# Four waits on TensorE's results ahead of the four gathers of a message group

### Which function is being tuned?

```python
row, col = (edge_index[0], edge_index[1])
message = jnp.concatenate([x[row], x[col], edge_feat], axis=1)
message = _mlp(message, W_msg, b_msg, g_msg, beta_msg)   # relu(h @ W + b), then a norm over all edges
agg = jax.ops.segment_sum(message, col, num_segments=node_feat.shape[0])
```

### What does the change do?

Each of the four gathers of group n now waits for one result of TensorE more, where the index allows it: the first for the edge sum of group n-3, the second for the edge product of group n+2, the third for the fold of group n-4, the fourth for the message product of group n itself. The wait for the addition of group n-4 stays.

```diff
-            first = (MT * i + k) * SUP
+            n = MT * i + k
+            first = n * SUP
             for t in range(SUP):
+                if t == 0 and n >= 3:
+                    g.wait_ge(s_mm.sem, s_mm.at(n - 3))
+                if t == 1:
+                    g.wait_ge(r_mm.sem, r_mm.at(min(n + 2, SV - 1)))
+                if t == 2 and n >= 4:
+                    g.wait_ge(f_mm.sem, f_mm.at(n - 4))
+                if t == 3:
+                    g.wait_ge(m_mm.sem, m_mm.at(n))
                 g.indirect_dma_start(gbuf[:, k % 4, t, :], None, a_tab[:, :],
                                      bass.IndirectOffsetOnAxis(ap=src_i[:, first + t:first + t + 1], axis=0)).then_inc(g_land[k % 4], 16)
```

### What does the profiler show before the change?

The page is one execution under the profiler, slowest core; times in us unless marked ns, Lnnn a source line. Parts: engine busy times, 40 slices in busy tenths (PEclk is TensorE's granted clock), DMA queues, the critical chain, the costliest instruction groups (busy, mean ns, idle before and its releaser), DMA issues. The chain is left out here.

```text
span 7432.4 us, 125949 instructions
## 1 busy us (share of the span) xinstructions
PE 5492.1 (74%) x34346; PEld 3590.9 (48%) x34346; DVE 4203.0 (57%) x13388; ACT 4476.3 (60%) x9586; POOL 3255.3 (44%) x3411
## 2 busy tenths in 40 slices
PE   5444446776667776777777677777777999999998
PEld 4111114444444444444444444444445677777777
DVE  6565654444444444444444444444446799999997
ACT  4555535555555555555555555555554699999997
POOL 4666645555555555555555555555554100000000
PEclk9555556656666666566655656666655799999998
DMA  5343322322232223222322232223221111111111
GB/s 192 99 103 98 101 61 71 89 73 72 72 90 72 73 72 91 71 74 72 91 72 72 73 90 74 71 74 89 72 75 61 47 70 70 70 56 68 70 70 72
DMA packets 315554, 586.27 MB, mean 79 GB/s; under 512 B 129522, under 2 KB 185858, under 8 KB 306546
## 3 DMA queue, kind: packets, MB, share of 16 engines
q1 hardware_dynamic: 202882, 324.53, 14.1%
q0 software_dynamic: 103344, 158.83, 10.5%
q10 hardware_dynamic: 8640, 94.84, 3.2%
HBM read 426.94 MB, written 150.87 MB: 78 GB/s over the span
## 5 line engine op out<-in xcount | busy, mean ns | idle before, releaser
L965 POOL DMA_INDIRECT gbuf<-a_tab,src_i x2688 | 2589.1, 963 | 2013.4 <-DVE pre L1065 1210.3
L1065 DVE TENSOR_TENSOR pre<-psum,gbuf 128x384 f32<-128x384 f32 x806 | 447.7, 555 | 2481.4 <-remote 1720.5
L1052 PE MATMUL psum<-rhs,lhs 128*128 128x96 f32 x6448 | 1381.3, 383 | 0.0
L1052 PEld LDWEIGHTS psum<-rhs,lhs 128*128 128x128 f32 x6448 | 1250.0, 288 | 1.8 <-issue 1.3
L1186 ACT ACTIVATE x_all<-psum 128x588 bf16<-128x588 f32 x630 | 419.6, 666 | 1357.3 <-remote 1028.2
L1096 PE MATMUL psum<-msg,oh 128*128 128x388 f32 x1612 | 1119.8, 795 | 0.0
L1881 PE MATMUL psum<-x_all 128*128 128x294 bf16 x5208 | 1058.9, 289 | 52.3 <-DVE x_all L1874 16.9
L1873 DVE TENSOR_SCALAR x_all<-x_all,dstrel 128x588 bf16<-128x588 f16 x2604 | 959.8, 369 | 88.6
L1173 PE MATMUL psum<-x_all 128*128 128x294 bf16 x1260 | 405.2, 422 | 681.3 <-DVE x_all L1162 429.6
L1106 ACT ACTIVATE x_all<-psum 32x97 f32<-32x97 f32 x3224 | 773.2, 240 | 28.7
L1890 ACT ACTIVATE nf<-psum 128x588 bf16<-128x588 f32 x1302 | 762.9, 747 | 8.3 <-PE psum L1881 7.5
(11 more groups left out here) (226 smaller groups left out, 7030.4 us busy)
## 6 DMA issues: line engine op xcount, KB each, us to landing
adj_tab<-x_all ACTq DMA_DIRECT2D x60, 1543.5 KB
gbuf<-a_tab,src_i POOLq DMA_INDIRECT x3224
x_all<-dst_row SPq DMA_DIRECT2D x806, 64.0 KB
x_all<-attr_parts SPq DMA_DIRECT2D x807, 36.0 KB
x_all<-attr_parts SPq DMA_DIRECT2D x403, 72.0 KB
x_all<-adj_tab SPq DMA_DIRECT2D x30, 945.0 KB
nf<-adj_tab SPq DMA_DIRECT2D x30, 882.0 KB
spilled<-gbuf SPq DMA_DIRECT2D x134, 192.0 KB
```

What stands on the lines that cost most here:

```text
L965: g.indirect_dma_start(gbuf[:, k % 4, t, :], None, a_tab[:, :], bass.IndirectOffsetOnAxis(ap=src_i[:, first + t:first + t + 1], axis=0)).t ...
L1052: ins = pe.matmul(ps_m(k)[:, t, :], lhs[:, k % 2, t * TILE:(t + 1) * TILE], rhs[:, k % 2, :], start=True, stop=True)
```

### What were the times without the change?

| what | value |
|---|---|
| time, median of 3 | 7427.5 us |
| profiled execution | 7434.14 us, span 7432.4 us |
| PE busy | 5492.1 us (74%) |
| DVE busy | 4203.0 us (57%) |
| ACT busy | 4476.3 us (60%) |
| POOL busy | 3255.3 us (44%) |
| mean granted TensorE clock | 0.679 of full speed |

### What did the forecast say?

The prediction took a loop of late rows, late addition and late gather-buffer release as the bound; with POOL's gathers setting most steps, 806 x (5.69 - 5.05) = 516 us saved gave 6910 us, range 6600 to 7500.

### Faster or slower?

The kernel now needs 1.6% more time.

The kernel became slower: 7532.91 us (median of 8 runs) against 7416.55 us, a ratio of 1.0156 with a 95% interval of 1.0141 to 1.0171. The profiled execution after spans 7533.3 us, 100.9 us more than before. All of it lies in the message loop: from its first addition of gathered rows to its last the trace counts 4687.1 us, against 4581.2 us before (1056.1 to 5637.3).

What follows compares the result with a forecast made beforehand.

Steps and rivals of the forecast that it cites:

- the rows land late: Message loop: gathered rows land late, so the addition and the gather buffer's release are late; a group's addition comes some 20 us later.
- a slow landing behind a backlog: POOL's gathers: issued up to four groups ahead, they queue up; with nothing queued before, landing takes at most 3.9 us.
- The wait that the profile called remote: Addition on DVE: its 1498 us of waiting for something remote was taken as waiting on rows that had not landed.
- the added path had two steps to spare: From message product to addition ready: about 1.25 + 3.9 + 0.56 = 5.7 us, against two steps of 4.65 us, or 9.3 us.
- POOL's own 5.0 us of gathers: Message loop after the change: POOL's four gathers of 1.25 us each, 5.0 us, would set most steps.
- 3.9 us for the landing: Landing of a group's last gather: at most 3.9 us, read from the very first group, with nothing queued before it.
- 5.05 us: Message loop: predicted time of a step after the change, against 5.69 us before.
- the 516 us of gain: Message loop: predicted saving, 806 x (5.69 - 5.05) = 516 us.
- gathers which run far ahead cost the kernel something: POOL's gathers: running far ahead makes rows land late; tying POOL to PE would save 516 us without removing work.
- a landing that stays near 8 us: Message loop: 5.9 us a step, or 6.2 with wake-ups, about 7760 us; chance of slower by over 0.5% 0.28.

### Why was the prediction wrong?

**That the rows land late was misread.** The prediction took the 20 us between a group's last gather and its addition for a slow landing behind a backlog, which the waits would remove. The DMA packets show the last gather landing 2.24 us after its issue begins, before the change as after it. The 20 us were lead: rows lay ready for 14.1 us in the median group. The wait that the profile called remote was not one for rows. In the case that the prediction read, the addition that began at 3030.48 us had its rows since 3011.3 us; what it waited for was the signal of a message product whose matmuls were recorded as done at 3022.72 us, and this signal is in the trace at 3030.46 us.
**That the added path had two steps to spare was wrong; this is the step that failed.** The prediction allowed the fourth gather, its landing and the addition 5.7 us after the product, and set two steps, 9.3 us, against them, so that they would cost nothing and POOL's own 5.0 us of gathers would set the step. The 5.7 us came out, 5.73 us in the median group from the product's end to the addition's end, but with luck: up to the start of the last gather it took 2.26 us (median), and from there to the addition 2.67 us, where the sum had 1.25 us for the issue and 3.9 us for the landing. In one group of the trace after, 2.59 us went by from the product's end at 3019.80 us until its signal was in the trace. The two steps were not to spare. In VectorE's program the one-hots (tables of 0 and 1) that TensorE needs one step later, for a side job of the loop, the early counts, stand behind the addition, and TensorE waited 1.15 us for them, until 3027.15 us. The ends of that product and of the second one after it lie 12.18 us apart, 6.09 us a step (5.82 us on average), where the prediction's sum had 5.05 us. This link is not the only one, as the waits cost 2.6 to 2.8% without it too (below). Nor did POOL set the step: it sat idle ahead of its gathers for 1786.7 of 4000 us. So the 516 us of gain did not come, and the kernel lost 116 us.

**The main cause of the slowdown** is that all gathers of a group now end in the step of the group's own message product, so that the landing of the last one lies in TensorE's loop instead of ahead of it. The number that shows it: with only the wait on the fourth gather, for the group's own product, the kernel took 7390.59 us against 7285.61 us of the kernel before (1.013); with the same single wait for the product one group earlier it took 6935.22 us against 7288.96 us (0.9519), and the additions that start within 1 us of their landing fell from 96% to 32%. Moving all four waits one group earlier gave 0.9671; leaving out the fourth alone, so that the first three still hold the gathers in that step, gave 1.0174. That waiting for TensorE as such costs POOL too much is refuted by the runs with the waits one group earlier. How much of the time is lost by the late rows themselves, and how much by TensorE's lower clock that came with them, is not shown (below).

**What was right in part.** That gathers which run far ahead cost the kernel something, and that pacing them can pay, holds: paced one group earlier, the kernel is 4.8% faster. But the harm seen beside running ahead is to TensorE's signals (below), not to the rows; that it is what the pacing cures is not shown. The side that the prediction named for a slower kernel, a landing that stays near 8 us, did not occur either; the landing was 2.25 us and the kernel slower all the same.

**What stays open.** Putting the one-hots ahead of the addition took the changed kernel from 1.0156 to 1.0036 and the kernel before to 0.9765. So this link carries part of the delay in both, and the waits still cost 2.6 to 2.8% without it; the rest of the way from the addition to TensorE was not isolated. The clock is the other open end. TensorE's granted clock in the loop (1500 to 5500 us) fell from 0.61 to 0.56 with the change. Its busy time a step rose from 2862.07 / 703 = 4.07 us to 3032.99 / 687 = 4.41 us, while its idle time a step fell from 1.62 to 1.41 us: by TensorE's own account the longer step is all busy time. The clock is not the whole of it. Among the steps from one product's end to the next in which at least 98% of the time had the lower level (1.2 GHz), the median is 4.65 us before and 5.72 us after (means 5.74 and 5.90 us), and with the single wait it is 4.65 us for the product one group earlier and 5.23 us for the group's own (means 5.35 and 5.74 us). But the share of time at the upper level (2.4 GHz) also fell, from 22% to 12% (1500 to 5000 us), and no run separates the two. Here is the stretch of the kernels before and after (us, busy time and instructions by engine, granted clock, DMA share, GB/s).

```profile
1500.00:5500.00 4000.00, 2862.07 (x10279) 1800.10 (x10279) 1752.65 (x5459) 2086.98 (x5486) 2255.62 (x2344) 0.61 0.30 77
...
1500.00:5500.00 4000.00, 3032.99 (x10052) 1879.18 (x10052) 1700.95 (x5343) 2082.32 (x5369) 2216.56 (x2290) 0.56 0.29 75
```

### What carries over to other kernels?

Before a prefetch is delayed, find out how far ahead it lands, from the DMA's packets and not from the wait that follows; lead time looks just like latency if only issue and use are compared. When a prefetch is paced by the consumer's progress, pace it by a result at least one step earlier than the one it must meet, and count the slack along the program order of the engine that consumes it, since what stands behind the wait there is held up too. Here one index made the difference between 1.3% slower and 4.8% faster. A pacing that fails should be tried one step looser before it is dropped.

### What did the runs show of the hardware that was not expected?

In the kernel before, TensorE's signals reach the other engines late while POOL issues a long run of gathers. The table sets each signal of a message product against the last product that ended ahead of it, by what POOL was doing at that end (a run being gathers with under 0.5 us between them; signals that the trace lost, and the few over 15 us, are left out). Where two signals follow one end, the first of them must be that of a product before, so the delays are lower bounds:

| POOL at the product's end, kernel before | signals | median delay, us | over 1 us late |
|---|---|---|---|
| idle | 202 | 0.01 | 12% |
| 1st or 2nd gather of a run | 42 | 0.01 | 10% |
| 3rd or 4th | 86 | 0.01 | 24% |
| 5th to 8th | 276 | 2.90 | 96% |
| 9th and later | 87 | 3.78 | 99% |

The timeline of the kernel before shows such a hold. The edge sum (line 1096) at 3018.35 us ends at 3019.85 us, and POOL goes on with gathers to 3027.90 us; ScalarE's relu, which needs the signal of that sum, starts at 3029.66 us, 0.07 us after the signal in the trace.

```profile
3018.35 1.50 PE L1096 MATMUL psum<-msg,oh 128*128 128x388 f32 x2
...
3020.72 2.00 PE L1052 MATMUL psum<-rhs,lhs 128*128 128x96 f32 x8
...
3026.96 0.94 POOL L965 DMA_INDIRECT gbuf<-a_tab,src_i  x1 [0.30 <-issue]
...
3029.66 0.52 ACT L1073 ACTIVATE msg<-pre 128x384 f32<-128x384 f32 x1 [4.54 <-issue]
```

Between 3029.59 and 3030.58 us seven of TensorE's signals arrive in the trace (two of edge sums, two of edge products, one each of a fold, a message product and an early count). The message product alone takes 2.00 us, so the work was done before and only the signals were held. In the kernel with all four waits the place in a run tells less: 65% are late at the third or fourth gather and 42% at the fifth to eighth. With the fourth wait alone, asking for the product one group earlier, runs of 11 gathers or more hold 11% of the gathers instead of 58%, and the 90th percentile of the delay falls from 7.29 to 3.49 us (from 7.9 to 5.8 us if each product is given one signal at most). This goes with that kernel's gain over the kernel before, but no run changed the delay alone, so it is argued and not shown; nor is it shown what holds the signals. "Perfetto Trace Analysis" of the Trainium skill, section "Tensor Engine Instruction (MATMUL, LD_WEIGHTS)", says that TensorE's recorded end is an estimate and that the signal is pushed only when PSUM has acknowledged the write. The trace agrees in that the two need not coincide; with POOL idle they lie 0.01 us apart in the median.
